# Nine weight slots in the last expert layer, and fewer identity matmuls in an eight-core transformer kernel

## The diff under test

The last layer's ring has nine slots: the four shared ones, two new ones in SBUF, the one over the key weights and the two over the key ring. Room for the two comes with a smaller scratch area for descriptors. Fewer identity matmuls are issued: one in place of two (in the last expert layer one in place of three) between a norm's transposes and what reads them; none in place of four behind the fourth pair of the first expert layer; one in place of two ahead of the matmul that adds the halves, in each expert layer; and two in place of five at each of four places at the end of the last attention.

```diff
-    SHARED, EARLY_RING, LATE_RING = 4, 9, 7
+    SHARED, SPARE, EARLY_RING, LATE_RING = 4, 2, 9, 9
...
-        self.late = list(self.early)
+        self.late = self.early + [self.slot(f"_spare{r}") for r in range(self.SPARE)]
...
-                if r == self.SHARED:
+                if r == self.SHARED + self.SPARE:
                     sp.wait_ge(self.keys.row_ready, 1)
-                elif r == self.SHARED + 1:
+                elif r == self.SHARED + self.SPARE + 1:
                     sp.wait_ge(self.x3.score_done, self.x3.EARLY_FREE)
...
-    BRIDGES, ROUTE_BRIDGE = ((0, 2, 0), (2, 2, 3), (10, 2, 3), (12, 3, 3)), 4
+    BRIDGES, ROUTE_BRIDGE = ((0, 1, 0), (2, 1, 3), (10, 1, 3), (12, 1, 3)), 4
...
-            if i == self.LEAD and not self.biased:
+            if i == self.LEAD and k in (1, 2):
                 P.keep_busy(self.ROUTE_BRIDGE, 3)
...
-        P.keep_busy(2, 3)
+        P.keep_busy(1, 3)
         pe.wait_ge(P.acc_ready, k + 1)
...
-    BRIDGE = 5
+    BRIDGE = 2
...
-    nc = bacc.Bacc("TRN2", target_bir_lowering=False, num_devices=N_CORES)
+    nc = bacc.Bacc("TRN2", target_bir_lowering=False, num_devices=N_CORES, dynamic_dma_scratch_size=2048)
```

## What the kernel has to compute

```python
x = x + tanh(g_xattn[0]) * L0_xattn(layernorm(x), ctx, mask0, ...)
x = x + tanh(g_ffn[0])   * L0_ffn(layernorm(x), ...)     # 8 experts, top 2, width 96
x = x + tanh(g_xattn[1]) * L1_xattn(layernorm(x), ctx, ctx, mask1, ...)
x = x + tanh(g_ffn[1])   * L1_ffn(layernorm(x), ...)     # 32 experts, top 8, width 96
x = x + tanh(g_xattn[2]) * L2_xattn(layernorm(x), ctx, ...)
x = x + tanh(g_ffn[2])   * L2_ffn(layernorm(x), ...)     # 8 experts of 176, shared one of 352
x = x + tanh(g_xattn[3]) * L3_xattn(layernorm(x), ctx, ...)   # q, k, v and softmax rounded to 8 bits
x = x + tanh(g_ffn[3])   * L3_ffn(layernorm(x), ...)     # 16 experts of 128, top 2, 2 shared

# L3_ffn, every expert on every token:
y = gelu(x @ g + gb) * (x @ w1 + b1)
y = y @ w2 + b2          # weighted by the routing, the two shared ones added
```

## The kernel as it stood

| | before |
|---|---|
| median time of the runs | 638.82 us |
| lowest time, which is that of one of these executions | 638.58 us |
| span of the profiled execution, slowest core (core 1) | 637.5 us |
| spans of the eight cores in it | 627.3 to 637.5 us |
| mean granted TensorE clock, by core | 0.970 to 0.989 |
| TensorE matmuls busy | 584.8 us (92%) |
| VectorE, ScalarE, GpSimd busy | 67%, 62%, 41% |
| identity matmuls (line 77) | 164, 48.0 us, 398 ns each |
| chain that ended last | PE 61%, issue 18%, DVE 11%, DMA 5% |

### Its profile

How to read it: one execution, slowest core, us unless ns; L and a number is a source line. 1 busy time by engine, 2 the same in 40 slices (tenths; PEclk the granted TensorE clock), 3 DMA queues, 4 the chain that set the end, 5 groups by cost and what they waited for, 6 DMA issues and landing times.

```text
span 637.5 us, 11698 instructions; the slowest of 8 cores (627.3 to 637.5 us)
## 1 busy us (share of the span) xinstructions
PE 584.8 (92%) x4343; PEld 318.8 (50%) x4343; DVE 424.4 (67%) x729; ACT 392.5 (62%) x695; POOL 262.0 (41%) x253
## 2 busy tenths in 40 slices
PE   5987999999999799999999999678999999998896
PEld 2664545464575344444444454334555555555442
DVE  1366555141214449898998998968899999997541
ACT  4145342752543465877877778431899999998631
POOL 2000010000060004545454455463799998999400
PEclk9999997999999999999999999969999999999999
DMA  8962460019930312544535543682344444449002
GB/s 225 277 166 73 116 150 0 2 32 242 226 68 15 117 49 73 178 160 150 200 135 177 184 145 136 168 236 81 105 124 110 124 113 119 123 104 349 19 15 88
DMA packets 51337, 82.51 MB, mean 129 GB/s; under 512 B 6046, under 2 KB 38207, under 8 KB 51282
## 3 DMA queue, kind: packets, MB, share of 16 engines
q1 hardware_dynamic: 51282, 81.77, 44.3%
HBM read 62.98 MB, written 18.49 MB: 128 GB/s over the span
## 4 chain that ended last, share of the span: by engine, by line
PE 61%; issue 18%; DVE 11%; DMA 5%; POOL 3%; ACT 2%; SPq 0%; POOLq 0%; ACTq 0%; DVEq 0%
PE banks L1381 24%; PE banks L1730 11%; PE banks L1764 6%; DVE x_largest L1886 3%; PE banks L1391 3%; PE banks L1775 2%; PE banks L628 2%; DMA w_down<-in_f_w_down 2%; PE banks L623 2%; PE banks L77 2%; DMA k_parts<-k_part 2%; DVE x_r8T L1900 2%; PE banks L637 2%; PE banks L342 1%; POOL x_feature L1149 1%
## 5 line engine op out<-in xcount | busy, mean ns | idle before, releaser
L1381 PE MATMUL banks<-k_wkv,k_ctx 128*125 128x512 f32 x384 | 170.4, 593 | 1.3 <-ACT banks L1444 1.3
L1844 ACT ACTIVATE x_steps<-banks,x_bias,q_pair_scale 112x1000 uint16<-112x1000 f32 x96 | 113.7, 1184 | 29.6 <-PE banks L1730 25.4
L1886 DVE TENSOR_REDUCE x_largest<-banks 112x1 f32<-112x500 f32 x192 | 122.8, 674 | 13.0 <-PE banks L1730 11.8
L1730 PE MATMUL banks<-x_kS,q_qS 96*112 96x500 bf16 x384 | 113.3, 391 | 3.7 <-DVE x_largest L1886 3.6
L1381 PEld LDWEIGHTS banks<-k_wkv,k_ctx 128*125 128x125 f32 x384 | 69.5, 188 | 78.8 <-issue 78.6
L1519 POOL TENSOR_TENSOR k_k<-k_scale,k_whole 125x1536 f32<-125x1536 f32 x15 | 42.1, 2809 | 101.5 <-DVE k_whole L1564 98.5
L1878 POOL TENSOR_SCALAR values<-x_v_steps 125x256 f16<-125x256 f32 x72 | 77.6, 1078 | 6.3
L1873 POOL TENSOR_TENSOR x_v_steps<-values,k_row 125x256 f32<-125x256 f32 x96 | 68.4, 723 | 20.6 <-DVE values L1911 19.8
L1516 POOL TENSOR_TENSOR k_part<-k_rest,k_part 128x750 bf16<-128x750 f32 x30 | 47.3, 1578 | 39.2 <-ACT k_part L1464 35.5
L1764 PE MATMUL banks<-ident,x_steps 112*128 112x112 bf16 x768 | 53.8, 213 | 6.7 <-DVE x_r8T L1900 3.8
L1764 PEld LDWEIGHTS banks<-ident,x_steps 112*128 112x128 bf16 x768 | 44.0, 99 | 28.7 <-issue 13.4
(11 more groups left out here) (289 smaller groups left out, 867.2 us busy)
## 6 DMA issues: line engine op xcount, KB each, us to landing
x_kS<-k_parts SPq DMA_DIRECT2D x47, 375.0 KB, 3.6
k_parts<-k_part SPq DMA_DIRECT2D x45, 375.0 KB, 2.8
k_ctx<-in_all_ctxT SPq DMA_DIRECT2D x16, 750.0 KB, 4.8
w_in<-in_f_w_in SPq DMA_DIRECT2D x20, 384.0 KB
w_down<-in_f_w_down SPq DMA_DIRECT2D x20, 192.0 KB
w_in<-in_f_w_in SPq DMA_DIRECT2D x10, 352.0 KB
w_in<-in_f_w_in SPq DMA_DIRECT2D x6, 512.0 KB
w_down<-in_f_w_down SPq DMA_DIRECT2D x10, 176.0 KB
```

Source lines behind the costliest of these rows:

```text
L1381: last = nc.tensor.matmul(self.kv_ps[t // 2 % self.PAIR_RING][:, t % 2, :], self.ctx[s % self.CTX_RING][:, c, j * KP:(j + 1) * KP], self.w ...
L1730: return self.P.nc.tensor.matmul(bank, self.queries.qS[:, g // self.NC, :], slot[:, at:at + KC], start=True, stop=True)
L1844: nc.scalar.activation(self.steps[g % 2][:, 0:self.CHUNK].rearrange("p (k n) -> p k n", k=2), self.score_ps[g % 2], ACT.Exp, bias=self.bia ...
L1886: nc.vector.tensor_reduce(self.largest[:, p % 2, 2 * c + k:2 * c + k + 1], self.first_bank(g, k), X_AXIS, ALU.max).then_inc(self.max_done, 1)
```

## On the chip

Faster: a run takes 0.53% less time than it did.

On the chip on which both kernels were timed, 20 executions each, the kernel before took 638.64 us in the median and the changed kernel 635.93 us. Executions in which one die ran at a lower clock are left out of every ratio, but not of the medians. The ratio is 0.9947, with a 95% interval of 0.9922 to 0.9971: 3.4 us less (1.9 to 5.0 us), where the two medians lie 2.7 us apart. The profiled execution of the changed kernel took 635.2 us with a span of 633.4 us on its slowest core (core 5).

What follows compares the result with a forecast made beforehand. TensorE's program order was taken to bound the kernel where the change acts. The terms 2.0 + 1.1 + 0.1 + 0.3 = 3.5 us less gave 635.3 us, with a range of 632.5 to 639.2 us.

Steps and rivals of the forecast that it cites:

- The waits for weights: Last expert layer: nine slots take off two pairs' waits of 0.89 and 1.10 us, 2.0 us less.
- The bridges at the last attention's end: Last attention's end: two identity matmuls for five save nothing, 0.31, 0.40 and 0.35 us by place, sum 1.1 us.
- Fewer identity matmuls behind the norms and ahead of the matmuls that add the halves: Norms and sums: under 0.1 us saved at each where the copies end last, 0.3 us in all.
- The first expert layer's four identity matmuls: First expert layer: dropping the four ahead of TensorE's turn on the first gated pair gives under 0.1 us.
- The clock: Idle gaps replacing identity matmuls may bring one more 10 us low-clock stretch, costing about 4.6 us; time 639.9 us.

## Review

### Why the prediction was right, and where its terms were off

The prediction of 635.3 us lies 0.6 us under the measured 635.93 us and inside its range, and 3.5 us of expected gain stand against 3.4 us by the ratio. The main cause of the outcome is the one it named: in the last expert layer two of nine pairs of experts waited for their weights, and with nine slots they no longer do. With the slots alone the layer, from its router to the matmul that adds the halves, took 19.76 to 19.77 us on all eight cores, against 21.27 to 23.30 us before, and the kernel's time fell by 2.4 us (0.5 to 4.2 us). Four terms were summed, though, and their errors cancelled: on the core that was slowest before, the slots gave 2.43 us, the last attention's end 0.96 us and the other two nothing. That the sum came so close is luck in part.

**The waits for weights, put at 2.0 us, were undersized.** The prediction took the idle time that the timeline names, 0.89 and 1.10 us on the slowest core. On that core the layer got shorter by 2.43 us, from 22.20 to 19.77 us. What is missing is in the spacing, as the timeline of TensorE in the kernel before shows (start, duration):

```profile
620.84 0.65 PE L362 MATMUL banks<-w_down,hT 128*64 128x256 f32 x4
621.33 1.03 PE L342 MATMUL banks<-x_kS,xnT 128*64 128x256 f32 x8
```

The two waiting pairs started 2.99 and 3.31 us behind their predecessors, where 1.94 and 1.99 us are the distances at the same places after the change, which is 1.05 and 1.32 us too much. Where nothing waits, a pair's first multiply starts 0.16 us before the modelled end of the instructions ahead of it (621.33 against 621.49 us). With a wait it does not, and the idle time is counted from that end (623.42 to 624.32 us for the first wait). So a wait cost its idle time and this overlap, some 0.2 us more each time here.

On two other cores the prediction missed more: they took 23.30 and 23.15 us for the layer before, with idle times of 1.78 and 1.60 us. The clock fell there. The kernel before, core 5, timeline of TensorE and a window:

```profile
619.13 1.08 PE L342 MATMUL banks<-w_in,xnT 128*64 128x256 f32 x8 [1.78 <-DMA w_down<-in_f_w_down]
...
621.80 1.92 PE L342 MATMUL banks<-w_in,xnT 128*64 128x256 f32 x8
```

```profile
620.30:623.70 3.40, 3.40 (x18) 1.49 (x16) 0.54 (x2) 0.45 (x2) 0.00 (x0) 0.50 0.01 4
```

After 1.78 us without work the pair runs at full clock, the next one takes 1.92 us in place of 1.08. The layer took 3.53 us longer there than with nine slots, 1.75 us more than the idle time; on core 2, with one wait of 1.19 us and no fall, it was 0.31 us more. So the fall cost about 1.4 us. In the four profiled executions with seven slots the layer took 20.63 to 27.79 us by core, in the four with nine slots 19.76 to 19.77 us on all 32 cores. The slots took away a mean and also a spread, and the slowest core sets the time. With seven slots 5 of 32 cores fell in this layer, behind single waits of 1.60 to 2.69 us, the longest of them with 10.2 us at half clock; three cores with waits of 1.70, 1.75 and 2.46 us did not. That a wait for a DMA throws TensorE back to the low clock is what the Trainium skill tells in "TensorE: Matmul & The Clock Gate", section "HAM oscillation — how this bites in real kernels", for waits of about 3 to 5 us. The traces here agree that falls come with such waits, and have them behind shorter ones too, but not behind each.

**The bridges at the last attention's end, put at 1.1 us, gave 0.96 us.** These bridges are the identity matmuls between the small dependent steps there, two in place of five at each of four places. The stretch from the last weighted sums to the output projection fell from 5.59 to 4.63 us on every core, with the whole change and with this part alone. In the time of the kernel with this part alone it could not be seen (ratio 0.9996, 0.9970 to 1.0023). The four places gave 0.00, 0.32, 0.36 and 0.28 us, by the distances between the starts of the TensorE steps (1.50 to 1.50, 1.42 to 1.10, 1.30 to 0.94 and 1.37 to 1.09 us), against predicted 0, 0.31, 0.40 and 0.35 us. What sets each place now is VectorE's step plus the hand-over, as it did at the first place before. The way to predict it was right: when the result is ready on VectorE, against when TensorE starts.

**Fewer identity matmuls behind the norms and ahead of the matmuls that add the halves, put at 0.3 us, gave nothing.** This step failed. From the transposes to the router it is 0.77, 0.76, 1.02 and 1.02 us in the four expert layers, before and after alike, and from the start of the last down-multiply to the matmul that adds the halves 0.91 us in each, wherever the clock is full. The prediction gave each place a little under 0.1 us, while it held that the copies end last there; a place where the copy ends last gives nothing, and it named no row for the copies' ends. In the last norm it is ScalarE's copy, behind a table load, that ends last. Timeline of the changed kernel:

```profile
608.29 1.28 ACT L88 ACT_TABLE_LOAD   x1
...
609.24 0.38 PE L77 MATMUL banks<-ident 128*128 128x512 bf16 x1
...
609.58 0.20 ACT L88 ACTIVATE table_trials<-consts 1x1 f32<-1x1 f32 x1
609.69 0.25 ACT L188 ACTIVATE xnT<-banks 128x128 f32<-128x128 f32 x1
609.99 0.62 PE L331 MATMUL banks<-f_router_w,xnT 128*128 128x16 f32 x4 [0.37 <-ACT xnT L188]
```

The table load ends at 609.57 us, 0.16 us after the transposes, a trial and the copy follow, and the router starts at 609.99 us, 1.02 us behind the start of the transposes, the same with one identity matmul as with three before. The load's 1.28 us agrees with the 1283 ns that the Trainium skill gives for the load itself in "ScalarE: Activation LUTs", section "What ACT_TABLE_LOAD costs". Ahead of the last sum, the matmul that adds the halves starts 1.62 us after the start of the last down-multiplies before and 1.61 us after the change, where the trace names VectorE's copy as what it waits for.

**The first expert layer's four identity matmuls, put at under 0.1 us, gave 0.00 us.** From the start of the up-multiplies to TensorE's first turn it is 3.83 us in both kernels. Right in size, as the same reading was used as at the attention's end: VectorE's gated pair comes last.

**The clock, named as the strongest way to a slower kernel, did come, and cost less than the price put on it.** Without the first expert layer's four identity matmuls TensorE is idle for 1.0 us, and on 6 of 26 cores it then fell to half clock at about 80 us (0 of 32 with them in place, but 24 of these were on a chip where 0 of 8 fell without them too, so that the link is suggested and not shown). Such a fall cost 1.2 to 2.6 us, not 4.6 us: the prediction took a stretch of 10 us at 0.54 of the clock and counted the missing 0.46 of it as time lost, while these falls last 3.4 to 6.8 us. Nor does a stretch at half clock cost half its length everywhere. In the second attention, cores of the kernel before with 10.2 us at half clock took 46.98 to 47.27 us and the others 45.14 to 45.18 us, about 2 us apart. VectorE was busy for 8.89 of 10 us there, which may be why; that was not tested. In the profiled execution of the changed kernel the two cores that fell ended at 629.9 and 630.7 us, below the slowest at 633.4 us, so the fall did not set that time. How much it takes from the median time of many executions was not measured.

### What to carry to other kernels

The idle time that a profile names ahead of an instruction was here the lower bound of what a wait cost; measure the distance between starts against the same distance where nothing waits, on every core, since the slowest core sets the time and may be the one on which the wait also brings the clock down. Here slots for the whole of the last layer's weights were worth more than the idle time that they took away, 2.4 against 2.0 us on the slowest core.

A filler on TensorE, as these identity matmuls are, cost time only where it ended after what it covers: compare its end with the end of the copy, table load or reduction that the next step waits for, and take out just the difference. Where another engine came last the filler cost nothing, and it may hold the clock, so leave it.

### What the runs showed of the hardware that was not expected

The same kernel took 638.64 us on one chip and 659.67 us on the next. It was not profiled on the second, but all four kernels that were, two of them with nine slots and two with seven, show a third level of the granted clock there. The window from 258 to 272 us on core 0: the kernel before on the first chip, then the kernel with the nine slots alone on the second.

```profile
258.00:272.00 14.00, 14.00 (x47) 7.06 (x47) 12.74 (x12) 10.51 (x16) 7.48 (x4) 1.00 0.41 139
```

```profile
258.00:272.00 14.00, 14.00 (x38) 6.55 (x37) 10.59 (x11) 9.23 (x14) 5.93 (x3) 0.81 0.45 158
```

The trace has 38 matmul records here in place of 47, but no price can be read from that: the changed kernel on the first chip has 43 in this window at full clock. A stretch that can be compared is that from the second norm's transposes to the third's, with 12.96 to 12.98 us at 0.81 against 12.11 us at 1.00. On the first chip no record of either kernel was at this level. The Trainium skill, in "TensorE: Matmul & The Clock Gate", section "Seeing it yourself", tells of a limit of the whole die at 13/16 of the clock, 0.8125. The level in the trace agrees. That it holds a whole die at once differs from what was measured: cores 0 and 1, 2 and 3, 4 and 5, 6 and 7 go together. In the kernel with the nine slots alone, cores 4 and 5 had 14 stretches at 0.81, 116 us in all, and cores 6 and 7 of the same die 15 stretches, 112 us. A single further execution of the whole change, not on the second chip, had six cores at 0.81 in the early stretches, where an execution on the same chip of the kernel before without the first expert layer's four identity matmuls, had none of it, so the level comes and goes on one chip too. None of it touched the stretch behind the last weighted sums, which took 32.95 to 32.99 us with the whole change each time.
